# A token tower on one core: folding the first stage's weights at the head, preparing the others behind h(0)

## Chip, cores and metric

One core of a Trainium2 chip. The metric is the device time of one execution in microseconds (us).

## What is computed

Token ids (32 sequences of 512 tokens) are hashed in pairs, and each hash picks a row of 128 values from a table. The row is projected to 256 values; an mLSTM layer and a mixture-of-experts block are added to it, each behind a layer norm. The reference, cut:

```python
ids = hash_ids(token_ids, N_BUCKETS)
h = emb_weight[ids]
h = jnp.einsum('bse,me->bsm', h, proj_weight) * scale
h = h + _L0_attn_ref(_layernorm(h, axis=-1), Wq, Wk, Wv, Wog, Wi, bi, Wf, bf, ln_w, ln_b, Wout)
h = h + _L0_ffn_ref(_layernorm(h, axis=-1), enc_W, ..., ln_g, ln_b)
```

where the attention part projects to q, k, v, gates, runs a gated recurrence over time and projects back with Wout, and the feed-forward part runs encoder, router (top 2 of 8), experts, decoder and a layer norm.

## The kernel before, in words

The host only lays arrays out; the program is one function, `tower`, with one block of code per engine: TensorE (PE, matmuls), VectorE (DVE), ScalarE (ACT), GpSimd (POOL) and SyncE (SP, which only issues DMAs). Engines are synchronised by hand with semaphores: an instruction adds to one when it is done, `wait_ge` holds an engine until one has reached a value.

**Steps and stages.** A sequence b passes through stages named by a letter: g (gather its rows, POOL), h (projection, gates, `h_eT` the first PE transpose of the gathered rows), c (the recurrence in chunks, `c_us` its first product, `W` its decay weights), t (output projection with woutT, `t_y`), f (encoder and router), x (experts, decoder), l (last layer norm and store). `AHEAD` says how far ahead of x, in steps, a stage runs: in step b the stages g of b+3, h of b+2, c of b+1, t and f of b, x of b-1 and l of b-2 are interleaved. `ORDER` lists, engine by engine, the parts of one step in the order in which they are issued; each engine works through its list strictly in that order. `run_all` (line 317) runs the steps -3 to 33. So step -3 only gathers for sequence 0, step -2 runs h(0), step -1 runs c(0) and h(1), step 0 runs t(0), f(0), c(1), h(2), and from step 1 on every stage has work.

**The head.** SP issues the tokens and then 37 loads in a row, all on one semaphore, `loaded` (lines 331 to 347). POOL and DVE hash the ids (lines 432, 433, 661 to 674). PE waits for *all* loads and for the hash, then transposes the hash (line 1050); DVE turns it into indices (676 to 680), and only then can POOL gather (line 444, four gathers per sequence). In the same place everything that is made of the weights is made, on DVE, and waits for `loaded` too (lines 687 to 733): small constants; the projection, scaled and centred, multiplied on PE into all attention weights `wall` (line 1069, the result is `wfold`, and `wfh`, `wfl` are its high and low halves, which h uses for its exact products); sums on PE that fold halves into biases (lines 1055, 1057, 1060); and the casts and splits of encoder, expert, router and decoder weights. PE and ACT wait for the 35th of these (`PREPARED`) before h(0).

**Shared buffers.** The raw expert weight `we1raw` lies in `W`, which c(0) overwrites (SP's loads of W, line 386); the raw `encw` lies in `hid`, `c2sw` in `z`, `wall` and others in `gb`, `wfold` in `sp`. Those are first written by stages f, x and l.

Of the kernel before, what the change touches and what calls it, by code (L numbers as in the profile page):

```python
# [66 lines left out]
def tower(nc, A, out):  # L67
    with ExitStack() as ctx:
# [3 lines left out]
        def sem(name):  # L72
            return ctx.enter_context(nc.semaphore(name))
# [243 lines left out]
        def run_all(name, eng, parts):  # L317


            for b in range(-3, NB + 2):  # L320
                run_step(name, parts, b, b % 2, b // 2)

        NLOADS = 33
# [3 lines left out]
        def _(sp_):  # L327
# [3 lines left out]
            loads = [(ident[:], A["ident"]), (headmask[:], A["headmask"]), (headsel[:], A["headsel"]),  # L331
                     (iota8[:], A["iota8"].broadcast_to((P, E))),
                     (scale[:], A["scale"].broadcast_to((P, 1))), (projT[:], A["projT"]),
                     (wall[:], A["wall"].rearrange("(t p) n -> p t n", p=P)), *((bfi[NH * c:NH * (c + 1)], A["bfi"]) for c in range(NT)),
                     (mixw[:], A["mixw"]), (mixb[:], A["mixb"]),
# [8 lines left out]
                     (lnb[:], A["lnb"].broadcast_to((P, D)))]  # L344
            assert len(loads) == NLOADS + 4
# [184 lines left out]
        def _(act):  # L530
            act.wait_ge(prep, PREPARED)
# [115 lines left out]
            def x_dec(b, u, half, j):  # L647
# [4 lines left out]
            run_all("act", act, {"h_eT": h_eT, "h_proj": h_proj, "h_gates": h_gates, "h_k": h_k, "h_og": h_og,  # L652
                                 "h_sg": h_sg, "h_dc": h_dc, "h_dec": h_dec, "h_ex": h_ex, "c_exp": c_exp, "c_num": c_num, "c_hoT": c_hoT,
                                 "t_xnT": t_xnT, "f_enc": f_enc, "f_route": f_route, "f_top": f_top, "h_qbd": h_qbd,
                                 "x_out": x_out, "x_c2s": x_c2s, "x_dec": x_dec})

        @block.vector
        def _(dve):
# [28 lines left out]
            dve.wait_ge(loaded, LOADED)  # L687
            dve.wait_ge(pconst, 8)
            dve.tensor_copy(chunksel[:].rearrange("q (c h) -> q c h", h=NH), bc1(ident[0:NH, 0:NH], (NH, NT, NH))).then_inc(prep, 1)
            pairs = ident[0:NG, 0:NG].rearrange("q (c h) -> q c h", h=NH)  # L690
            dve.tensor_reduce(chunkmask[:], pairs, mybir.AxisListType.X, ALU.add).then_inc(prep, 1)
            dve.tensor_reduce(chunksum[:], pairs.rearrange("q c h -> q h c"), mybir.AxisListType.X, ALU.add).then_inc(prep, 1)
            dve.tensor_reduce(halfmask[:], ident[:].rearrange("p (r t) -> p r t", t=L), mybir.AxisListType.X, ALU.add).then_inc(prep, 1)
# [15 lines left out]
            dve.tensor_scalar(be1n[:], be1n[:], -1.0, None, ALU.mult).then_inc(prep, 1)
            dve.tensor_scalar(woutT[:], woutT[:], 0.5, None, ALU.mult).then_inc(prep, 1)  # L710
            dve.tensor_scalar(s2cwh[:, :, 0:M], s2cw[:], 0.5, None, ALU.mult)
            dve.tensor_scalar(s2cwh[:, :, M:2 * M], s2cw[:], 0.5, None, ALU.mult).then_inc(prep, 1)
            dve.wait_ge(pprep, 1)
            dve.tensor_scalar(decw[:], decw[:], 0.5, None, ALU.mult).then_inc(prep, 1)
            dve.tensor_tensor(s2cb[:], X[1][:, 0:1], s2cb[:], ALU.add).then_inc(prep, 1)
            dve.tensor_tensor(decb[:], X[2][:, 0:D], decb[:], ALU.add).then_inc(prep, 1)
# [10 lines left out]
            dve.wait_ge(prep, 25)
            dve.tensor_copy(wfh[:], wfold).then_inc(prep, 1)
            dve.wait_ge(prep, 30)
            for dst, src in ((we1, we1raw), (rw1, rw1raw)):  # L730
                dve.tensor_tensor(dst[M:2 * M], src[M:2 * M], dst[M:2 * M].bitcast(F32), ALU.subtract).then_inc(prep, 1)
# [603 lines left out]
```

## Time and profile before

| | us |
|---|---|
| median of 3 runs | 2169.64 (2168.19 to 2171.3) |
| the profiled execution | 2171.87 |
| its span in the profile | 2170.1 |
| PE busy | 2040.9 (94%) |
| DVE busy | 1665.4 (77%) |
| POOL busy | 1054.3 (49%) |
| ACT busy | 962.0 (44%) |

The chain of work that ended last is PE for 74% of the span. Of the span's 40 equal slices (54 us each) PE is busy at 90% or more in all from the fifth to the 38th; the first four show 20, 60, 70 and 80%. Times in the trace count from the span's start; L1050 is line 1050 of the kernel before. PE's matmuls are pipelined and their ends are modelled, so a busy PE is not PE at its peak. "PEclk" is the granted clock as a share of 2.4 GHz; 0.5 is 1.2 GHz.

### The profile page before, as it was taken

How to read it: one execution, taken by the hardware profiler on the slowest of the kernel's cores; microseconds unless marked ns; L12 is line 12 of the kernel's file. 1: busy time of each engine (PE TensorE's matmuls, PEld its weight loads, DVE VectorE, ACT ScalarE, POOL GpSimd, SP SyncE). 2: the span in 40 equal slices, each digit the busy share in tenths (PEclk: the TensorE clock that was granted, in tenths of full speed). 3: DMA queues.
4: the chain of work that ended last, by engine and by line, in shares of the span. 5: the costliest groups of instructions: out<-in, count | busy, mean ns of one | idle time of the engine just before them, and what ended most of it. 6: DMA issues, size and time to landing. Idle time of an engine off the chain costs nothing.

```text
span 2170.1 us, 41928 instructions
## 1 busy us (share of the span) xinstructions
PE 2040.9 (94%) x14243; PEld 1372.1 (63%) x14243; DVE 1665.4 (77%) x4723; ACT 962.0 (44%) x2561; POOL 1054.3 (49%) x1166
## 2 busy tenths in 40 slices
PE   2678999999999999999999999999999999999986
PEld 1455666666666666666676666666666666676552
DVE  3347878888888888888888888888778888888754
ACT  0444454445445444454454444444444454454310
POOL 1444545545654455566545545664454566544312
PEclk8678999999999999999999999999999999999998
DMA  3112222122222211222222122222211222221201
GB/s 96 35 35 74 78 81 69 40 69 84 84 84 74 75 64 43 81 84 84 74 84 69 47 64 84 84 84 74 73 65 43 82 84 84 74 84 57 68 33 41
DMA packets 78276, 151.29 MB, mean 70 GB/s; under 512 B 11624, under 2 KB 62576, under 8 KB 73840
## 3 DMA queue, kind: packets, MB, share of 16 engines
q1 hardware_dynamic: 73968, 140.22, 20.6%
q0 software_dynamic: 4096, 8.40, 1.5%
q8 instruction: 114, 1.87, 0.3%
q14 instruction: 98, 0.80, 0.1%
HBM read 122.38 MB, written 26.21 MB: 68 GB/s over the span
## 4 chain that ended last, share of the span: by engine, by line
PE 74%; POOL 7%; issue 6%; ACT 4%; DVE 3%; DMA 3%; SPq 1%; POOLq 0%; DVEq 0%; ACTq 0%
PE Y L1276 9%; PE Y L1260 8%; PE X L269 6%; PE X L271 6%; PE X L270 6%; PE X L1220 5%; PE Y L1248 5%; PE X L1179 4%; PE Y L1249 4%; PE X L1196 3%; ACT hid L644 3%; PE X L1169 2%; POOL W L487 2%; POOL cbd L500 2%; PE X L1160 2%
## 5 line engine op out<-in xcount | busy, mean ns | idle before, releaser
L1001 DVE SCALAR_TENSOR_TENSOR hid<-Y,be1n,gb 128x512 f32<-128x512 f32 x512 | 368.3, 746 | 75.3 <-PE Y L1249 69.8
L601 ACT ACTIVATE W<-W,acol 128x64 f32<-128x64 f32 x1024 | 255.1, 334 | 258.8 <-POOL W L487 258.6
L453 POOL TENSOR_TENSOR rs<-vareps,mhalf 128x4 f32<-128x4 f32 x32 | 32.3, 1010 | 665.0 <-DVE vareps L759 665.0
L1260 PE MATMUL Y<-hid,we 128*64 128x512 f32 x1024 | 268.4, 613 | 2.3 <-DVE hid L1001 2.3
L1276 PE MATMUL Y<-decw,hid 128*128 128x256 f32 x1024 | 237.5, 385 | 5.0 <-ACT hid L644 1.5
L1248 PE MATMUL Y<-conth,we 128*128 128x512 f32 x512 | 233.9, 457 | 3.9 <-DVE hid L1001 2.1
L1276 PEld LDWEIGHTS Y<-decw,hid 128*128 128x128 f32 x1024 | 189.4, 190 | 38.1 <-ACT hid L644 14.2
L1249 PE MATMUL Y<-contl,we 128*128 128x512 f32 x512 | 202.4, 395 | 0.0
L500 POOL TENSOR_TENSOR cbd<-cst,blockmask 128x264 f32<-128x264 f32 x224 | 192.3, 882 | 12.2 <-PE X L1169 9.4
L1179 PEld LDWEIGHTS X<-vh,W 128*64 128x64 f32 x4096 | 151.9, 143 | 49.4 <-issue 27.9
L608 ACT ACTIVATE num<-X 128x264 f32<-128x264 f32 x128 | 49.5, 386 | 277.1 <-PE X L1179 277.1
L744 DVE COPY kg<-X 128x400 f32<-128x400 f32 x128 | 73.1, 571 | 125.4 <-PE X L271 125.4
L487 POOL TENSOR_TENSOR W<-W,future 128x512 f32<-128x512 f32 x128 | 163.3, 1285 | 7.8 <-DMA W<-gd 7.8
L444 POOL DMA_INDIRECT e<-in_emb,idxs x128 | 137.2, 1072 | 58.3 <-issue 31.0
L1179 PE MATMUL X<-vh,W 128*64 128x33 f32 x4096 | 157.4, 226 | 0.3
L1248 PEld LDWEIGHTS Y<-conth,we 128*128 128x128 f32 x512 | 96.7, 189 | 89.9 <-issue 47.3
L625 ACT ACTIVATE sp<-X,encb 128x512 f32<-128x512 f32 x128 | 88.4, 691 | 138.5 <-PE X L271 138.5
L466 POOL TENSOR_SCALAR vh<-v,rs,rsr 128x256 f32<-128x256 f32 x256 | 141.6, 567 | 7.2 <-POOL rsr L461 7.2
L1196 PE MATMUL X<-woutT,hoT 128*128 128x256 f32 x512 | 124.8, 387 | 0.0
L840 DVE TENSOR_TENSOR W<-X,W 128x512 f32<-128x512 f32 x128 | 87.6, 684 | 42.6 <-ACT W L601 42.3
L1196 PEld LDWEIGHTS X<-woutT,hoT 128*128 128x128 f32 x512 | 95.0, 191 | 38.3 <-issue 25.5
L544 ACT ACTIVATE hh<-X 128x256 f32<-128x256 f32 x128 | 49.0, 383 | 155.9 <-PE X L271 155.6
(239 smaller groups left out, 4625.5 us busy)
## 6 DMA issues: line engine op xcount, KB each, us to landing
gb<-gs SPq DMA_DIRECT2D x32, 2048.0 KB, 7.2
W<-gd SPq DMA_DIRECT2D x128, 256.0 KB, 3.9
out<-z SPq DMA_DIRECT2D x32, 512.0 KB, 2.9
gdec<-dec SPq DMA_DIRECT2D x32, 256.0 KB, 3.2
decT<-gdec SPq DMA_DIRECT2D x32, 256.0 KB, 4.2
e<-in_emb,idxs POOLq DMA_INDIRECT x128, 2.6
W<-in_we SPq DMA_DIRECT2D x2, 512.0 KB
gb<-in_wall SPq DMA_DIRECT2D x1, 784.0 KB
```

Of the source, the lines that this page charges most:

```text
L444: pool.indirect_dma_start(out=e[:, u, c, :], out_offset=None, in_=A["emb"], in_offset=bass.IndirectOffsetOnAxis(ap=idxs[:, u, c:c + 1].bit ...
L466: pool.tensor_scalar(vh[:, r, c, :, 0:DV], v[:, c, :].rearrange("p (h d) -> p h d", d=DV), rs[:, u, c:c + 1], rsr[:, r, c:c + 1], ALU.mult ...
L487: pool.tensor_tensor(r, r, bc1(future[:], (P, NH, L)), ALU.add).then_inc(masked.sem, 1)
L500: pool.tensor_tensor(cbd[:, slot(s)].rearrange("p (g n) -> p g n", n=HW), bc1(cst[:, s - 1], (P, 2, HW)), blockmask[:].rearrange("p h d -> ...
L601: ins = act.activation(W[:, c, h * L:(h + 1) * L], W[:, c, h * L:(h + 1) * L], ACT.Exp, bias=acol[:, c, h:h + 1], scale=-1.0)
L1001: dve.scalar_tensor_tensor(out=hid[:, ch % 4, :], in0=Y[ch % 2][:], scalar=be1n[:, ch:ch + 1], in1=gb[:, ch // 2, :], op0=ALU.max, op1=ALU ...
L1179: ins = mm(X[2][r * L:(r + 1) * L, h * DV1:(h + 1) * DV1], W[:, c, h * L:(h + 1) * L], vh[:, r, c, h, :], start=False, stop=h == NH - 1)
L1196: ins = mm(X[3 + j][:, c * D:(c + 1) * D], hoT[:, k, (2 * j + c) * P:(2 * j + c + 1) * P], woutT[:, k, :], start=k == 0, stop=k == 1)
L1248: mm(Y[ch % 2][:], w, conth[:], start=True, stop=False)
L1249: mm(Y[ch % 2][:], w, contl[:], start=False, stop=True).then_inc(w1_t.sem, 1)
L1260: mm(Y[2][x:x + M, :], we2[:, ch, :], hid[:, ch % 4, :], start=ch == 1, stop=j == NCH // 2 - 1).then_inc(w2_t.sem, 1)
L1276: ins = mm(Y[j][:, c * D:(c + 1) * D], hid[:, k, t:t + P], decw[:, k, :], start=k == 0, stop=k == 3)
```

## The change

The loads are split into three groups. The identity has a semaphore of its own, `ident_in`; then come nine loads on `fold_in` (projT, scale, wall, headmask, headsel and four copies of bfi), then 27 on `loaded`, with iota8 last. PE's transpose of the hash waits for `ident_in`. DVE, after its index work, waits for the nine and runs the folding of wall at once, with the small constants in between (semaphores `fold` and `prep`, nine each); PE keeps only the transposes and the wall product there. PE and ACT begin h(0) after these eighteen.

All else is put behind h(0): in DVE's list `late_experts` (four instructions) between steps -2 and -1 and `late_rest` (fourteen) between steps -1 and 0; in PE's `late_sums`, into PSUM banks Y instead of X, between steps -2 and -1. SP waits for the first four (`LATE1`) before step -1; PE and ACT wait for all eighteen (`LATE`) before step 0. The diff, cut:

```diff
@@ sync: loads @@
-            loads = [(ident[:], A["ident"]), (headmask[:], A["headmask"]), (headsel[:], A["headsel"]),
-                     (iota8[:], A["iota8"].broadcast_to((P, E))),
-                     (scale[:], A["scale"].broadcast_to((P, 1))), (projT[:], A["projT"]),
-                     (wall[:], A["wall"].rearrange("(t p) n -> p t n", p=P)), *((bfi[NH * c:NH * (c + 1)], A["bfi"]) for c in range(NT)),
-                     (mixw[:], A["mixw"]), (mixb[:], A["mixb"]),
+            sp_.dma_start(ident[:], A["ident"]).then_inc(ident_in, 16)
+            first = [(projT[:], A["projT"]), (scale[:], A["scale"].broadcast_to((P, 1))),
+                     (wall[:], A["wall"].rearrange("(t p) n -> p t n", p=P)), (headmask[:], A["headmask"]), (headsel[:], A["headsel"]),
+                     *((bfi[NH * c:NH * (c + 1)], A["bfi"]) for c in range(NT))]
+            for dst, src in first:
+                sp_.dma_start(dst, src).then_inc(fold_in, 16)
+            loads = [(mixw[:], A["mixw"]), (mixb[:], A["mixb"]),
...
@@ sync: steps @@
+            run_all("sync", sp_, parts, -3, -1)
+            sp_.wait_ge(late, LATE1)
+            run_all("sync", sp_, parts, -1)
@@ scalar @@
-            act.wait_ge(prep, PREPARED)
+            act.wait_ge(fold, FOLDED)
+            act.wait_ge(prep, CONSTS)
...
+            run_all("act", act, parts, -3, -1)
+            act.wait_ge(loaded, LOADED)
+            run_all("act", act, parts, -1, 0)
+            act.wait_ge(late, LATE)
+            run_all("act", act, parts, 0)
@@ vector @@
-            dve.wait_ge(loaded, LOADED)
+            dve.wait_ge(consts, 4)
+            dve.wait_ge(fold_in, 16 * 9)
+            dve.wait_ge(ident_in, 16)
             dve.wait_ge(pconst, 8)
...
+            def late_experts():
+                dve.wait_ge(loaded, LOADED)
+                for dst, src in ((we1, we1raw), (rw1, rw1raw)):
+                    dve.tensor_copy(dst[:], src).then_inc(late, 1)
+                dve.wait_ge(late, 2)
+                for dst, src in ((we1, we1raw), (rw1, rw1raw)):
+                    dve.tensor_tensor(dst[M:2 * M], src[M:2 * M], dst[M:2 * M].bitcast(F32), ALU.subtract).then_inc(late, 1)
+
+            def late_rest():
...
+                dve.tensor_scalar(woutT[:], woutT[:], 0.5, None, ALU.mult).then_inc(late, 1)
...
+                dve.wait_ge(late, LATE - 2)
+                for dst, src, high in ((encwl, encwr, encwh), (c2swl, c2swr, c2swh)):
+                    dve.tensor_tensor(dst[:], src, high[:].bitcast(F32), ALU.subtract).then_inc(late, 1)
+                dve.wait_ge(late, LATE)
...
+            run_all("dve", dve, parts, -3, -1)
+            late_experts()
+            run_all("dve", dve, parts, -1, 0)
+            late_rest()
+            run_all("dve", dve, parts, 0)
@@ tensor @@
-            pe.wait_ge(loaded, LOADED)
+            pe.wait_ge(ident_in, 16)
             pe.wait_ge(hashed, 8)
             pe.transpose(X[0][:, 0:P], hf[:], ident[:]).then_inc(hash_t, 1)
...
+            def late_sums():
+                pe.wait_ge(loaded, LOADED)
+                pe.wait_ge(pconst, 6)
...
+            run_all("pe", pe, parts, -3, -1)
+            late_sums()
+            run_all("pe", pe, parts, -1, 0)
+            pe.wait_ge(late, LATE)
+            run_all("pe", pe, parts, 0)
```

**PE, behind h(0).** Before, the last part of h(0) (the transposes of the gates `kg`) is followed by the first products of c(0), `wv` by `kg` and `qbd` by `kT`:

```order
L271 MATMUL X<-eTh,wfl 128x512
L1107 MATMUL X<-cr,chunksum 8x16
L1114 MATMUL X<-mst,chunksel 32x8
L1134 MATMUL X<-ident,ex 128x96
L1136 MATMUL X<-dc,headsel 128x8
L1129 MATMUL X<-ident,kg 128x128 x8
L1154 MATMUL X<-wv,kg 64x132 x4
```

Now:

```order
L1170 MATMUL X<-ident,ex 128x96
L1172 MATMUL X<-dc,headsel 128x8
L1165 MATMUL X<-ident,kg 128x128 x8
L1103 MATMUL Y<-halves,gb 64x1 x8
L1105 MATMUL Y<-decw,halves 128x256 x4
L1107 MATMUL Y<-we,hid 8x64 x16
L1190 MATMUL X<-wv,kg 64x132 x4
L1196 MATMUL X<-qbd,kT 64x256 x4
```

Between the two stand 28 matmuls of `late_sums` (8, 4 and 16), which stood behind the transpose of the hash before; c(0) on PE waits until they are issued.

**DVE, the head.** Before, from the copies of the wall product out of PSUM (`Y`) to the last split before h(0) (`sp` holds wfold):

```order
L722 COPY sp<-Y 128x392
L723 COPY sp<-Y 128x392
L726 CAST we<-W 128x2048
L726 CAST rw<-gb 128x64
L726 CAST encwh<-hid 128x1024
L726 CAST c2swh<-z 128x512
L728 CAST wfh<-sp 128x1040
L731 TENSOR_TENSOR we<-W,we 64x2048
L731 TENSOR_TENSOR rw<-gb,rw 64x64
L733 TENSOR_TENSOR encwl<-hid,encwh 128x1024
L733 TENSOR_TENSOR c2swl<-z,c2swh 128x512
L733 TENSOR_TENSOR wfl<-sp,wfh 128x1040
```

Now, over the same stretch and to the first instruction of h(0), `eTl`:

```order
L727 COPY sp<-Y 128x392
L728 COPY sp<-Y 128x392
L730 CAST wfh<-sp 128x1040
L732 TENSOR_TENSOR wfl<-sp,wfh 128x1040
L765 TENSOR_TENSOR eTl<-X,eTh 128x512
```

The split of the wall product now follows its copies out of PSUM directly; the casts of we1, rw1, encwh and c2swh no longer stand between them.

**DVE, end of step -1.** Now, with `[waits ...]` the semaphores of a row:

```order
L860 SCALAR_TENSOR_TENSOR ex<-G,GF 32x128
L934 SCALAR_TENSOR_TENSOR hoT<-sgT,hoT 128x512 [waits sgT_ok,hwT_ok] x2
L745 TENSOR_SCALAR encb<-encb 128x4
L746 TENSOR_SCALAR c2sb<-c2sb 128x4
L747 TENSOR_SCALAR be1n<-be1n 128x16
L748 TENSOR_SCALAR woutT<-woutT 128x512
L749 TENSOR_SCALAR s2cwh<-gb 128x4x64
L750 TENSOR_SCALAR s2cwh<-gb 128x4x64
L752 CAST encwh<-hid 128x1024
L752 CAST c2swh<-z 128x512
L754 TENSOR_SCALAR decw<-decw 128x1024 [waits pprep]
L755 TENSOR_TENSOR s2cb<-Y,s2cb 128x1
```

Before, the two hoT products were followed at once by the copy of `cst`, the first part of c(1); now fourteen instructions stand there, the first ten of which are shown.

## Rows read from the trace of the kernel before

**Rows 1.** Stretches of the program: busy us (count) per engine, granted clock, DMA.
```profile
core 0: us, PE busy (x) PEld busy (x) DVE busy (x) ACT busy (x) POOL busy (x), PEclk, DMA share, GB/s
...
26.00:47.00 21.00, 10.16 (x68) 7.24 (x69) 15.17 (x43) 0.00 (x0) 4.94 (x5) 0.85 0.05 12
...
47.00:100.00 53.00, 33.36 (x259) 23.17 (x258) 14.98 (x46) 21.64 (x65) 23.48 (x31) 0.58 0.15 36
...
216.00:281.00 65.00, 63.76 (x451) 43.33 (x450) 52.49 (x149) 29.97 (x80) 33.11 (x36) 1.00 0.23 71
```

**Rows 2.** Timeline, 0 to 27 us: start, duration, engine, line; idle before.
```profile
5.97 0.29 DVE L674 TENSOR_TENSOR qbd<-qbd 128x128 f32<-128x128 f32 x1
...
26.19 0.47 PE L1050 MATMUL X<-ident,qbd 128*128 128x128 f32 x1 [26.19 <-DMA lnb<-in_lnb]
```

**Rows 3.** Timeline, 26 to 47 us: gathers, folding, first transpose of embeddings.
```profile
28.73 0.35 DVE L697 TENSOR_SCALAR sp<-gb,scale 128x256 f32<-128x256 f32 x1
...
29.80 0.35 DVE L703 TENSOR_SCALAR gb<-sp,mv 128x256 f32<-128x256 f32 x1
...
33.12 1.26 POOL L444 DMA_INDIRECT e<-in_emb,idxs  x1 [0.30 <-issue]
...
34.47 2.90 PE L1069 MATMUL Y<-gb 128*128 128x392 f32 x8 [1.26 <-DVE gb L719]
...
37.41 0.57 DVE L722 COPY sp<-Y 128x392 f32<-128x392 f32 x1 [2.99 <-PE Y L1069]
...
40.53 0.69 DVE L728 CAST wfh<-sp 128x1040 fp32r<-128x1040 f32 x1
...
45.47 1.23 DVE L733 TENSOR_TENSOR wfl<-sp,wfh 128x1040 fp32r<-128x1040 f32 x1
...
46.76 0.47 PE L1079 MATMUL X<-ident,e 128*128 128x128 f32 x1 [9.39 <-DVE wfl L733]
```

**Rows 4.** DMA of the head: the same view of stretches.
```profile
0.00:9.50 9.50, 0.00 (x0) 0.00 (x0) 1.98 (x8) 0.00 (x0) 2.31 (x14) 1.00 0.45 128
...
14.50:26.20 11.70, 0.01 (x1) 0.01 (x1) 0.00 (x0) 0.00 (x0) 0.00 (x0) 1.00 0.95 242
```

**Rows 5.** View of line L444, all 128 gathers: issue to landing.
```profile
DMA to landing us min/median/max: 2.4/2.6/6.3
```

**Rows 6.** Timeline, 65 to 81 us: end of h(0), start of c(0).
```profile
67.47 0.28 DVE L832 SCALAR_TENSOR_TENSOR ex<-G,GF 32x128 f32<-32x128 f32 x1
...
68.68 1.97 PE L1129 MATMUL X<-ident,kg 128*128 128x128 f32 x8
...
68.95 5.66 SPq L386 DMA_DIRECT2D W<-gd  x4
...
72.75 1.91 POOL L479 TENSOR_TENSOR wv<-v,wq 128x1024 f32<-128x1024 f32 x1
...
74.80 0.72 PE L1154 MATMUL X<-wv,kg 64*64 64x132 f32 x8 [4.15 <-POOL wv L479]
```

**Rows 7.** Summed stretches 38.35 to 39.59 and 41.24 to 43.70: DVE alone.
```profile
sum 3.70, DVE 3.67; mean DVE 1.83
```

**Rows 8.** Timeline, 26 to 47 us: the sums on PE that move.
```profile
27.55 3.41 PE L1057 MATMUL X<-decw,halves 128*128 128x256 f32 x8
...
30.88 1.95 PE L1060 MATMUL X<-we,hid 128*8 128x64 f32 x32
```

**Rows 9.** Summed stretches at 30.33, 32.85, 39.60, 43.71: DVE alone.
```profile
sum 4.95, DVE 4.90; mean DVE 1.23
```

**Rows 10.** Timeline, 119 to 130 us: start of step 0.
```profile
122.23 1.54 DVE L906 SCALAR_TENSOR_TENSOR hoT<-sgT,hoT 128x512 f32<-128x512 f32 x2
...
124.90 2.45 PE L1196 MATMUL X<-woutT,hoT 128*128 128x256 f32 x8
...
128.59 0.46 PE L1154 MATMUL X<-wv,kg 64*64 64x132 f32 x8 [1.25 <-POOL wv L479]
```

**Rows 11.** View of line L466 (vh on POOL), 120 to 126 us.
```profile
L466 POOL TENSOR_SCALAR vh<-v,rs,rsr x8: 547/574/1501, 120.3 to 125.2; 128x256 f32<-128x256 f32 x8
```

More of the change, by code:

```diff
@@ L224, in tower @@
         passed = sem("passed")
+        ident_in = sem("ident_in")
+        fold_in = sem("fold_in")
         loaded = sem("loaded")
+        fold = sem("fold")
+        late = sem("late")
         tok_in = sem("tok_in")
@@ L315, in run_step, with run_all @@
                     parts[part](b + n, (u + n) % 2, half + (u + n) // 2, *arg)
-        def run_all(name, eng, parts):
-            for b in range(-3, NB + 2):
+        def run_all(name, eng, parts, first=-3, last=NB + 2):
+            for b in range(first, last):
                 run_step(name, parts, b, b % 2, b // 2)
-        NLOADS = 33
+        NLOADS = 27
+        LOADED = 16 * NLOADS
+        FOLDED, CONSTS, LATE1 = 9, 9, 4
+        LATE = 18
         block = ctx.enter_context(nc.Block())
@@ L343, in _ @@
                      (decb[:], A["decb"].broadcast_to((P, D))), (lng[:], A["lng"].broadcast_to((P, D))),
-                     (lnb[:], A["lnb"].broadcast_to((P, D)))]
-            assert len(loads) == NLOADS + 4
+                     (lnb[:], A["lnb"].broadcast_to((P, D))),
+                     (iota8[:], A["iota8"].broadcast_to((P, E)))]
+            assert len(loads) == NLOADS
             for dst, src in loads:
@@ L692, in _ @@
             dve.tensor_reduce(chunksum[:], pairs.rearrange("q c h -> q h c"), mybir.AxisListType.X, ALU.add).then_inc(prep, 1)
+            dve.wait_ge(pprep, 1)
+            dve.tensor_copy(projc[:], X[4][:, 0:2 * P].rearrange("p (t n) -> p t n", n=P)).then_inc(fold, 1)
             dve.tensor_reduce(halfmask[:], ident[:].rearrange("p (r t) -> p r t", t=L), mybir.AxisListType.X, ALU.add).then_inc(prep, 1)
@@ L710, in _ @@
[L710 to L716, printed above, removed]
@@ L727, in _ @@
[L727 to L731, printed above, removed]
-            for dst, src, high in ((encwl, encwr, encwh), (c2swl, c2swr, c2swh), (wfl, wfold, wfh)):
-                dve.tensor_tensor(dst[:], src, high[:].bitcast(F32), ALU.subtract).then_inc(prep, 1)
+            dve.tensor_copy(wfold[:, CV:CV + half_w], Y[0][:, 0:half_w]).then_inc(fold, 1)
@@ new lines, in _ @@
+            dve.tensor_copy(wfold[:, CV + half_w:CEND], Y[1][:, 0:half_w]).then_inc(fold, 1)
+            dve.wait_ge(fold, 7)
+            dve.tensor_copy(wfh[:], wfold).then_inc(fold, 1)
+            dve.wait_ge(fold, 8)
+            dve.tensor_tensor(wfl[:], wfold, wfh[:].bitcast(F32), ALU.subtract).then_inc(fold, 1)
+            dve.wait_ge(fold, FOLDED)
+            dve.wait_ge(prep, CONSTS)
+            def late_experts():
[5 more added lines that the diff above has]
+                    dve.tensor_tensor(dst[M:2 * M], src[M:2 * M], dst[M:2 * M].bitcast(F32), ALU.subtract).then_inc(late, 1)
@@ L1064, in _ @@
             ins.then_inc(pprep, 1)
-            pe.wait_ge(prep, 23)
+            pe.wait_ge(fold, 5)
             half_w = (CEND - CV) // 2
@@ L1071, in _ @@
             ins.then_inc(pprep, 1)
-            pe.wait_ge(prep, PREPARED)
+            pe.wait_ge(fold, FOLDED)
+            pe.wait_ge(prep, CONSTS)
+            def late_sums():
+                pe.wait_ge(loaded, LOADED)
+                pe.wait_ge(pconst, 6)
+                for k in range(4):
+                    for x in range(2):
+                        mm(Y[0][x * M:(x + 1) * M, 0:1], s2cw[:, k, :], halves[:, 0:1], start=k == 0, stop=k == 3)
+                for k in range(4):
+                    mm(Y[1][:, 0:D], halves[:], decw[:, k, :], start=k == 0, stop=k == 3)
+                for ch in range(NCH):
+                    ins = mm(Y[2][0:E, 0:M], be1pad[:, ch, :], we2[:, ch, :], start=ch == 0, stop=ch == NCH - 1)
+                ins.then_inc(pprep, 1)
             def h_eT(b, u, half):
```

63 lines of the change are left out of this document (27 added, 36 removed).

## The prediction

> **What bounds the kernel now.** I read the stretches of the program first. From 216 us on, TensorE (PE) is busy 63.76 of 65 us at full clock, and so it stays until the last stages; before 100 us it is not [rows 1]. The change touches no instruction of that steady part, so the whole question is by how much its start moves. The timeline of the head answers what it starts with. The hash of the token ids is done at 5.97 + 0.29 = 6.26 us, and then nothing computes until 26.19 us, when PE, which needs only the identity for its transpose, is released by the landing of the last of all loads, lnb [rows 2]. Behind that come 20.6 us of folding, which end in the first transpose of embeddings, h(0), at 46.76 us [rows 3]. Both stretches lie on the path: PE is idle 9.39 us before that transpose and waits for wfl, the last folded weight.
>
> **Part 1, the head.** Times with a prime (6.3') are those of the changed kernel. The transpose of the hash waits for ident_in alone. It is the third load, so it runs at 6.3' instead of 26.19, and everything that hung on it moves by 19.9 us: the last gather is issued at 33.12 - 19.9 = 13.2', lands 2.6 us after by the median, 6.3 by the longest [rows 5], so by 15.8 to 19.5'.
>
> Folding starts when its nine loads have landed. Up to and with wall the old queue carries 1.14 MB (three 64 KB tiles, 128 KB of projT, 784 KB of wall, 12.5 KB of small ones), and 9.5 us at 128 GB/s are 1.22 MB [rows 4]: wall had landed by 9.5. It is now issued three transfers earlier, with headmask, headsel and four small bfi behind it. DVE has its index work first: the transpose ends at 6.8', and with all that stood between it and the first fold the fold would come at 28.73 - 19.9 = 8.8'; a part of that now stands behind it. Between 6.8 and 9.5 I take 8.5'.
>
> From there the chain is: scale, statistics, subtraction 30.15 - 28.73 = 1.42 us; two PE transposes, one of which took 0.47, 0.75 with hand-overs; the copy of projc, no longer than the 0.57 copy beside it, 0.45; the wall product, 2.90; two copies at 0.57, overlapping, 1.10; wfh 0.69 and wfl 1.23 with hand-overs 2.0 [rows 2, 3]. That is 8.6 us. The product is the uncertain term. It ran at 2.90 us after several us of other matmuls, which now move away; after the 9.39 us idle of PE the stretch from 47 us shows a mean clock of 0.58, so mostly 1.2 GHz [rows 1, 3]. Between 2.90 and twice that, 5.80, I take 5.0, nearer the upper since PE will have been idle. So 10.75 us, and h(0) starts at 8.5 + 10.75 = 19.3', later than the gathers. **Gain 46.76 - 19.3 = 27.4 us.** The bounds are 15.8', when the gathers can have landed, and with the longest terms 9.5 + 11.5 = 21.0'.
>
> The gathers and the other 27 loads now overlap, with the 16 DMA engines 95% busy until 26.2 us [rows 4]. The trace has no gather in such a stretch; the nearest rows are the landings of 2.4 to 6.3 us [rows 5], the far bound is a gather that lands behind all loads, at 26.4'. I take the near one. The Trainium skill (DMA: Bandwidth & Descriptors, Queues, rings and completion order) states that each engine goes round its queues packet by packet, which would let the gathers through and leave the sum as it is; against it stands the fourth case below, 2157.3 us, and no row here shows either under load.
>
> **Part 2, behind h(0).** In the old clock, moved as one by 27.4 us. Three waits are put in front of c(0). (a) DVE is free at 67.75 and casts and splits we1 and rw1, 3.70 us [rows 6, 7]: done at 71.5. SP, which issued the loads of W at 68.95, now waits for that, because W holds the raw we1: +2.55 us for W and for decT queued behind it. (b) PE is done with its transposes at 70.65 and runs the late sums, which took 6.2 us from the end of the transpose at 26.66 to 32.83 [rows 2, 6, 8], to 76.9; the products of c(0) stood at 74.80: +2.1, or +4.0 if the last 1.95 run at half the clock. (c) POOL works at vh and wv up to 74.66, beside DVE, and this is where I weigh a resource that the diff doesn't show. A vh instruction takes 0.55 us; in h(1), beside the two hoT instructions of DVE (1.54 us together, two SBUF inputs), one took 1.501, that is 0.95 more [rows 10, 11]. So POOL stood until both were through. If it stands for all of (a), wv ends at 74.66 + 3.67 = 78.3: +3.6. The waits are parallel, the latest counts: between 2.55 and 4.5 I take **+3.6**.
>
> The Trainium skill (SBUF — State Buffer, section SBUF: two separate sides) says that VectorE and GpSimd share one port pair, locked for a whole instruction by whichever starts first. The 1.501 us agree with it. By that rule POOL may also get in between two DVE instructions and hold DVE; if it did so throughout, the sum would be that of the third case below, 2153.7 us, in place of 2150.0.
>
> **Part 3, before step 0.** DVE ends hoT at 123.77 and then runs the fourteen late instructions, 4.95 us [rows 9, 10], to 128.75. PE waits for all of them before t_y0, which began at 124.90 and took 2.45 us; eight passes of the same shape took 3.41 us at the head, after PE had idled [rows 8], and it will have idled here, so I take 3.4. The next product of c(1), which stood at 128.59, comes at 128.75 + 0.05 + 3.4 = 132.2: +3.6 us; with half a microsecond for DVE and POOL in each other's way **+4.1**. With the 2.45 and no contention it would be +2.7, at full clock some +2.0; if each long DVE instruction also waits for one of POOL's, 0.55 to 1.91 us each, some +7. ACT's new wait costs nothing beyond that: its first work needs masks that POOL makes after the wv that released PE at 128.59.
>
> What is moved off the head and costs nothing: the other constants on DVE (masks, blockmask, bfi) stand in its waits for PE's transposes and for the wall product, beside 5 us; all but three of them lay in the 2.07 us between 26.66 and 28.73, and without that cover they would cost about these. `loaded` lands near 26.2', 14 us before its first user at 67.8 - 27.4 = 40.4'.
>
> **The sum.** -27.4 + 3.6 + 4.1 = -19.7 us. Steady PE work follows without slack, so I expect the end to move by the same. The profiled execution took 2171.87 us, so 2152.2; the median of the three runs is 2.2 us lower, 2169.64, so **2150.0 us**.
>
> **The rivals.**
> - *POOL does not stand in the way and PE finds its full clock early.* For it: the median vh in h(1) took 0.574, and only one was held [rows 11]. Against: that one had long two-input work of DVE beside it, as all of these will. -27.4 - 2.1 (product at 2.90) + 2.55 + 2.0 = -25.0: 2144.7 us.
> - *POOL and DVE take turns* (the third case, with the forecast as the first). Each DVE instruction of (a) and of part 3 waits for a POOL instruction of 0.55 to 1.91 us and SP and PE with it: +4.5 and +7, so -15.9: 2153.7 us. Against: POOL's vh waited for both hoT instructions, not for one.
> - *The gathers land behind the loads* (the fourth case). h(0) starts at 26.7' and the rest stays: -20.1 + 7.7 = -12.4: 2157.3 us. For it: 95% busy engines; against: the landings of 6.3 at most.
> - *The change does not do what it says.* The nine folding loads land only with the mass, at 26.2'. Then h(0) starts at 26.2 + 10.75 = 37.0', a gain of 9.8 that parts 2 and 3 eat up but for 2.1: 2167.5 us. Against: 1.14 MB were through by 9.5.
> - *Slower: PE's clock stays low into the filled stretch.* The place is the first steps with all stages running. Those are filled to 63.76 of 65 us at clock 1.00 [rows 1]; each us of that work done at 1.2 GHz costs one more. The 19.7 us are gone when 19.7 us of such work more than now run at 1.2 GHz, and the kernel is slower by over 0.2% from 24 us on; 30 us would give 2180 us. The new idle before t_y0 speaks for it. Against: low clock has stood only where PE waited (0.58 with 33.36 of 53 us busy) [rows 1].
>
> **How the numbers follow.** A measurement of this kernel can tell about 0.2%, 4.3 us, from no change. Forecast 0.42 (own range 2147 to 2153), no contention 0.20, turns 0.18, late gathers 0.12, no early folds 0.04, low clock 0.04. The first four are faster by over 0.2%: 0.92; the fifth is the same: 0.04; the last is slower: 0.04. The range reaches from just below the no-contention case to past the late gathers, 2143 to 2160; it leaves out the last two and the tails of the bounds.
>
> **What would show it.** Right, if the first PE transpose stands near 6.3 us, h(0) near 19 us with wfl as its releaser, SP's first W load some 2.5 to 4.5 us after its gd landed, c(0)'s first product 3.6 us later against h(0) than now, t_y0 released by the last late instruction, and stretches of the steady part as long as before. Wrong, if h(0) is released by a gather, if vh and wv keep their 0.55 and 1.91 us beside the late work, or if the steady stretches have changed.

## The result, and the profile after

The changed kernel took 2148.17 us (median of four runs, 2144.2 to 2149.69), the kernel before 2170.47 us in the runs beside it (2168.19 to 2171.6): 0.9896 of the time, 95% interval 0.9879 to 0.9913. The forecast was 2150.0 us, range 2143 to 2160. The profiled run took 2148.8 us.

The timeline of the head (columns as in [rows 2]):

```profile
6.58 0.45 PE L1083 MATMUL X<-ident,qbd 128*128 128x128 f32 x1 [6.58 <-DVE qbd L688]
...
9.16 0.35 DVE L705 TENSOR_SCALAR sp<-gb,scale 128x256 f32<-128x256 f32 x1 [0.98 <-DMA bfi<-in_bfi]
...
11.84 4.44 PE L1092 MATMUL Y<-gb 128*128 128x392 f32 x8 [0.52 <-DVE gb L717]
...
16.32 0.57 DVE L727 COPY sp<-Y 128x392 f32<-128x392 f32 x1 [3.55 <-PE Y L1092]
...
18.13 1.24 DVE L732 TENSOR_TENSOR wfl<-sp,wfh 128x1040 fp32r<-128x1040 f32 x1
...
19.42 0.48 PE L1115 MATMUL X<-ident,e 128*128 128x128 f32 x1 [3.15 <-DVE wfl L732]
```

The hash is transposed at 6.58 us in place of 26.19 [rows 2], the first fold runs at 9.16 behind the last small bfi load, and h(0) starts at 19.42 in place of 46.76, still released by wfl [rows 3]. The wall product took 4.44 us in place of 2.90.

The same view around the start of c(0), where [rows 6] show it before:

```profile
40.79 7.46 POOL L474 TENSOR_SCALAR vh<-v,rs,rsr 128x256 f32<-128x256 f32 x8 [0.23 <-POOL rsr L469]
40.82 1.23 DVE L739 CAST we<-W 128x2048 fp32r<-128x2048 f32 x1
...
42.18 2.37 DVE L742 TENSOR_TENSOR we<-W,we 64x2048 fp32r<-64x2048 f32 x1
...
44.80 6.16 SPq L395 DMA_DIRECT2D W<-gd  x4
...
48.28 2.34 PE L1107 MATMUL Y<-we,hid 128*8 128x64 f32 x32
...
49.05 1.91 POOL L487 TENSOR_TENSOR wv<-v,wq 128x1024 f32<-128x1024 f32 x1
...
51.11 0.46 PE L1190 MATMUL X<-wv,kg 64*64 64x132 f32 x8 [0.50 <-POOL wv L487]
```

Three waits stand side by side: SP starts on W at 44.80, the sums end at 48.28 + 2.34 = 50.62, wv at 50.96. The last two lie close together, and wv is named as the releaser of c(0)'s first product. Against the start of h(0) that product stands at 51.11 - 19.42 = 31.69 us, before at 74.80 - 46.76 = 28.04.

And at the start of step 0, [rows 10] before:

```profile
100.57 1.54 DVE L934 SCALAR_TENSOR_TENSOR hoT<-sgT,hoT 128x512 f32<-128x512 f32 x2
...
102.04 0.16 DVE L745 TENSOR_SCALAR encb<-encb 128x4 f32<-128x4 f32 x1
...
106.93 0.73 DVE L760 TENSOR_TENSOR c2swl<-z,c2swh 128x512 fp32r<-128x512 f32 x1
...
107.71 3.38 PE L1232 MATMUL X<-woutT,hoT 128*128 128x256 f32 x8 [4.27 <-DVE c2swl L760]
107.85 1.91 POOL L487 TENSOR_TENSOR wv<-v,wq 128x1024 f32<-128x1024 f32 x1
...
111.02 0.46 PE L1190 MATMUL X<-wv,kg 64*64 64x132 f32 x8
```

t_y0 waits 4.27 us, and what ends that wait is the last late instruction. Last the stretches, to be read against [rows 1]:

```profile
core 0: us, PE busy (x) PEld busy (x) DVE busy (x) ACT busy (x) POOL busy (x), PEclk, DMA share, GB/s
...
19.40:72.00 52.60, 36.02 (x277) 26.31 (x279) 18.54 (x49) 20.65 (x63) 26.48 (x31) 0.63 0.27 72
72.00:125.00 53.00, 34.91 (x245) 25.48 (x245) 30.27 (x94) 19.27 (x58) 29.43 (x33) 0.63 0.15 36
...
190.00:255.00 65.00, 64.66 (x487) 44.02 (x485) 51.69 (x147) 31.89 (x88) 34.19 (x37) 1.00 0.23 71
```

The steady part is as filled as before, at full clock; the first steps run at a mean clock of 0.63, where the kernel before had 0.58 from 47 to 100 us [rows 1].

### The profile page after: what moved, and what is told of

It is laid out like the page before. It is cut to its first block, busy times and chain, and to the rows that moved or that the text cites. A ratio compares the mean times of both kernels' runs of the same rounds, so it can differ in the third digit from the quotient of the medians.

```text
span 2146.6 us, 41934 instructions
## 1 busy us (share of the span) xinstructions
PE 2043.9 (95%) x14243; PEld 1376.6 (64%) x14243; DVE 1667.1 (78%) x4723; ACT 961.7 (45%) x2561; POOL 1060.1 (49%) x1166
## 4 chain that ended last, share of the span: by engine, by line
PE 75%; issue 6%; POOL 6%; DVE 4%; DMA 4%; ACT 4%; SPq 0%; POOLq 0%; DVEq 0%; ACTq 0%
PE Y L1312 9%; PE Y L1296 8%; PE X L273 6%; PE X L275 6%; PE X L274 6%; PE X L1256 5%; PE Y L1284 5%; PE X L1215 5%; PE Y L1285 4%; PE X L1232 4%; ACT hid L653 3%; PE X L1205 3%; PE X L1196 2%; DMA gd<-G 2%; POOL cbd L508 2%
## 5 line engine op out<-in xcount | busy, mean ns | idle before, releaser
L474 POOL TENSOR_SCALAR vh<-v,rs,rsr 128x256 f32<-128x256 f32 x256 | 146.4, 586 | 7.2 <-POOL rsr L469 7.2
L273 PE MATMUL X<-wfh,eTh 128*128 128x512 f32 (+1 forms) x256 | 109.9, 429 | 7.9 <-DVE eTl L765 4.3
```

The costliest lines, as they stand in the source:

```text
L273: mm(dst, wh, xh, start=start, stop=False)
L474: pool.tensor_scalar(vh[:, r, c, :, 0:DV], v[:, c, :].rearrange("p (h d) -> p h d", d=DV), rs[:, u, c:c + 1], rsr[:, r, c:c + 1], ALU.mult ...
```

## The experiments

The table gives, from each kernel's timeline, the start of h(0), the first product of c(0) and h(1)'s transposes counted from it, the first product of c(1) counted from h(1), and h(2)'s transposes and the time.

| kernel | h(0) | c(0) | h(1) | c(1) | h(2) at | time |
|---|---|---|---|---|---|---|
| before | 46.76 | 28.0 | 51.6 | 30.3 | 151.1 | 2170.5 |
| changed | 19.42 | 31.7 | 55.1 | 36.5 | 130.9 | 2148.2 |
| ident_alone | 46.07 | 28.0 | 51.5 | 30.3 | 151.0 | 2171.2 |
| undo_deferral | 33.69 | 27.6 | 51.4 | 32.4 | 140.8 | 2163.4 |
| no_sp_wait | 20.01 | 31.9 | 54.8 | 36.5 | 130.8 | 2148.6 |
| experts_moved | 20.41 | 30.2 | 50.5 | 37.1 | 129.8 | 2149.4 |
| sums_moved | 19.77 | 31.8 | 53.8 | 36.8 | 131.6 | 2154.3 |
| both_moved | 21.46 | 28.2 | 52.2 | 34.7 | 128.0 | 2154.2 |
| wout_first | 20.18 | 31.9 | 53.8 | 33.3 | 129.3 | 2151.1 |
| rest_moved | 21.35 | 31.2 | 54.7 | 30.5 | 129.0 | 2150.2 |
| warm_head | 19.20 | 30.0 | 51.7 | 36.9 | 129.1 | 2148.9 |
| all_moved | 18.32 | 26.6 | 48.3 | 32.5 | 122.9 | 2141.6 |
| warm_all | 17.55 | 26.3 | 45.5 | 33.7 | 115.7 | 2133.8 |
| fill_only | 19.33 | 30.1 | 48.2 | 34.5 | 118.7 | 2138.2 |

Times of the nine kernels from ident_alone to warm_head are one run each (2169.5 to 2172.1 us for the kernel before beside them). From the sixth sequence's first transpose to the end, where the code is the same, the traces have 1825.0 to 1835.9 us. So one run's time cannot tell 3 us, and these kernels are judged by their first steps.

### The two halves of the head

**ident_alone**, the kernel before with

```diff
+sp_.dma_start(ident[:], A["ident"]).then_inc(ident_in, 16)
-pe.wait_ge(loaded, LOADED)
+pe.wait_ge(ident_in, 16)
 pe.transpose(X[0][:, 0:P], hf[:], ident[:]).then_inc(hash_t, 1)
+pe.wait_ge(loaded, LOADED)
```

> The kernel before with one edit: the identity has a semaphore of its own and TensorE transposes the hash without waiting for the other loads; the folds still wait for all loads. Theory: the gathers were never what h(0) waited for, so only the index work that stood between the last load (26.19 us) and the first fold (28.73 us) leaves the path: h(0) starts 1.5 to 2.5 us earlier, at about 44.9 us in place of 46.76, with wfl still its releaser, and the time falls by about 2 us. Rival: the late gathers held the head; then h(0) comes up to 19.9 us earlier.

A miss: 0.7 us, not 1.5 to 2.5, and no gain in the time. The gathers were early indeed, but what the index work frees on VectorE isn't on the path. Its timeline:

```profile
30.20 1.95 PE L1064 MATMUL X<-we,hid 128*8 128x64 f32 x32
...
33.78 2.90 PE L1073 MATMUL Y<-gb 128*128 128x392 f32 x8 [1.26 <-DVE gb L722]
...
46.07 1.12 PE L1083 MATMUL X<-ident,e 128*128 128x128 f32 x4 [9.39 <-DVE wfl L736]
```

In the old order PE's sums (30.88 us there, 30.20 here [rows 8]) stand ahead of the transposes of projTc, and the wall product moves only as far as they do, from 34.47 to 33.78. Early folds, and sums out of their way, make the 27.3 us; the early identity is needed for them and alone worth nothing.

**undo_deferral**, the changed kernel with late_experts and late_rest called on VectorE behind the folds, and late_sums on TensorE ahead of h(0):

```diff
+late_experts()
+late_rest()
 run_all("dve", dve, parts, -3, -1)
-late_experts()
 run_all("dve", dve, parts, -1, 0)
-late_rest()
...
+late_sums()
 run_all("pe", pe, parts, -3, -1)
-late_sums()
```

> The changed kernel with the deferral undone: late_experts, late_rest and late_sums stand behind the folds and ahead of h(0), on VectorE and on TensorE. The folds stay early. Theory: TensorE waits for the last load at 26.2 us, the sums take 6.2 us or more, so h(0) starts at 33 to 37 us in place of 19.4; behind it c(0) and t_y0 cost nothing, as in the kernel before (first product of c(0) 28.0 us after h(0), h(2)'s transposes 104.3 us after h(0) in place of 111.5). Sum: 14 to 17.5 us lost ahead of h(0), 7.2 won behind it, so 7 to 10 us slower than the changed kernel, 2155 to 2158 us. Rival: what the late work costs behind h(0) is as much as what it frees, and the time stays at 2148.

h(0) stands at 33.69, behind the sums, and c(0) again 27.6 us after it. So of the 27.3 us the early folds bring 13.1 and the deferral 14.3:

```profile
31.51 2.25 PE L1107 MATMUL Y<-we,hid 128*8 128x64 f32 x32
...
33.69 0.66 PE L1115 MATMUL X<-ident,e 128*128 128x128 f32 x4
...
111.19 1.54 DVE L934 SCALAR_TENSOR_TENSOR hoT<-sgT,hoT 128x512 f32<-128x512 f32 x2
...
117.55 0.46 PE L1190 MATMUL X<-wv,kg 64*64 64x132 f32 x8
```

With nothing late ahead of step 0 the first product of c(1) comes 117.55 - 112.73 = 4.82 us after the end of hoT, as before the change (128.59 - 123.77 = 4.82 [rows 10]); in the changed kernel it is 111.02 - 102.11 = 8.91. Yet from h(1) to h(2) this kernel takes 55.7 us in place of 52.8 before.

At h(2) the deferral is worth 140.8 - 130.9 = 9.9 us, at the upper end of what was expected. The one run was 14.6 us longer than the changed kernel's profiled one, outside what was expected; 5.3 of these lie in the part with the same code (1832.9 against 1827.6 us).

### What holds c(0)

**no_sp_wait** puts the raw we1 into hid (and encw, be1pad into h2), so that SP need not wait:

```diff
-we1raw = W[:, :, :].rearrange("p a b -> p (a b)")
+we1raw = hid[:, :, :].rearrange("p h s -> p (h s)")
...
-sp_.wait_ge(late, LATE1)
```

> The changed kernel with the raw we1 loaded into hid, and the raw encw and be1pad into h2, so that W is free from the start and SyncE's wait for the four late instructions falls away. Theory (VectorE's late casts hold GpSimd's vh and wv): the first load of W is issued about 2.5 to 3.2 us earlier against h(0), 22.2 in place of 25.4 us, and nothing else moves: the first product of c(0) stays 31.7 us after the start of h(0), h(1)'s transposes 55.1 us. Rival (SyncE's wait is the cost): both come up to 2.5 us earlier. Time 2146 to 2149 by the theory.

```profile
43.08 5.60 SPq L395 DMA_DIRECT2D W<-gd  x4
...
51.93 0.46 PE L1189 MATMUL X<-wv,kg 64*64 64x132 f32 x8 [0.29 <-POOL wv L486]
```

W is loaded 23.1 us after h(0) in place of 25.4, and the product stays at 31.9: beside the other two waits SP's costs nothing. No run has it alone.

**experts_moved** and **sums_moved** start from that kernel and move one of the other two:

```diff
-late_experts()
+extra["dve"][(-1, "c_p", 3)] = late_experts
```

```diff
-late_sums()
+extra["pe"][(-2, "h_q")] = late_sums_a
+extra["pe"][(-1, "c_us", 1)] = late_sums_b
```

(`extra` names a step and a part, ahead of which the function runs; late_sums_a are the s2c and decw sums, late_sums_b those of be1.)

> As the kernel with the raw we1 in hid, and late_experts moved on VectorE from ahead of step -1 to ahead of c_p3 of that step, where VectorE was idle 6.46 us; late_sums stay on TensorE ahead of c(0). Theory: with nothing on VectorE beside them GpSimd's eight vh take 4.4 us in place of 7.5 and wv ends 27.9 us after the start of h(0) in place of 31.5; but the sums of TensorE end 31.2 us after h(0), so the first product of c(0) moves only from 31.7 to about 31.3 us: two waits of the same length stood side by side. Rival (the casts alone cost the time): the first product comes 28.0 us after h(0), 3.6 us earlier. Second rival (the length of vh doesn't come from VectorE): vh stays at 7.5 us.

```profile
41.08 4.42 POOL L476 TENSOR_SCALAR vh<-v,rs,rsr 128x256 f32<-128x256 f32 x8 [0.23 <-POOL rsr L471]
...
46.31 1.91 POOL L489 TENSOR_TENSOR wv<-v,wq 128x1024 f32<-128x1024 f32 x1
48.75 1.95 PE L1109 MATMUL Y<-we,h 128*8 128x64 f32 x32
50.63 0.46 PE L1192 MATMUL X<-wv,kg 64*64 64x132 f32 x8
```

With no cast beside them the eight vh take 4.42 us in place of 7.46; wv is done at 48.22, and PE is still at its sums. The first product follows them, 30.2 us after h(0), a microsecond earlier than expected.

> As the kernel with the raw we1 in hid, and the late sums moved on TensorE: the s2c and decw sums into h(0) ahead of h_q, where TensorE stood idle 2.6 us, the be1 sums behind the first products of c(0), ahead of c_us1. late_experts stay on VectorE ahead of c(0). Theory (GpSimd held by VectorE's casts): wv still ends 31.5 to 31.8 us after the start of h(0), and the first product of c(0) stays 31.7 to 32 us after it. Rival (TensorE's sums are the cost): it comes 28 to 29 us after it.

```profile
41.26 7.48 POOL L476 TENSOR_SCALAR vh<-v,rs,rsr 128x256 f32<-128x256 f32 x8 [0.23 <-POOL rsr L471]
...
51.60 0.72 PE L1194 MATMUL X<-wv,kg 64*64 64x132 f32 x8 [7.51 <-POOL wv L489]
```

Now PE idles 7.51 us and waits for wv: 31.8 us, nothing won. **both_moved** has both edits:

> The moves of the two kernels experts_moved and sums_moved together: nothing late is left between h(0) and c(0). Theory: neither wait alone is worth more than 1.5 us, both together are worth all of part 2: the first product of c(0) stands 28.0 us after the start of h(0), as in the kernel before (28.05), 3.6 us earlier than in the changed kernel, and h(1)'s transposes 50 to 51.6 us after it in place of 55.1. Rival (a third wait stands behind the two): the first product stays above 29.5 us.

28.2 us: all of part 2 is back, where one edit alone brought 1.5 us or nothing. Its h(1) came 52.2 us after h(0), a little later than expected; the be1 sums now stand in c(0). That this kernel starts h(0) at 21.46 is another matter:

```profile
18.77 1.24 DVE L734 TENSOR_TENSOR wfl<-sp,wfh 128x1040 fp32r<-128x1040 f32 x1
...
21.46 0.87 PE L1119 MATMUL X<-ident,e 128*128 128x128 f32 x3 [4.54 <-issue]
```

wfl was done at 20.01. The only other thing that this transpose waits for is the gathers: of the gathers' 128 packets, 32 went after 18.1 us, as the view of the DMA queues has it for 18.1 to 26 us:

```profile
q0 software_dynamic: 32, 0.07, 3.9%
```

In the changed kernel all had gone by then, in rest_moved again 32 had not (h(0) at 21.35).

### What holds step 0

**wout_first** halves woutT first and lets t_y0 wait for that alone:

```diff
+extra["pe"][(0, "t_xnT")] = lambda: pe.wait_ge(late, LATE)
-pe.wait_ge(late, LATE)
+pe.wait_ge(late, LATE1 + 1)
 run_all("pe", pe, parts, 0)
```

> The changed kernel with the halving of woutT first among late_rest, and TensorE waiting ahead of step 0 for that one instruction only, for the rest ahead of t_xnT of step 0. Theory (of the step-0 cost, the wait of t_y0 is one half and GpSimd held beside VectorE the other): t_y0 starts within 1 us of the end of hoT, about 5 us earlier than now, but wv of c(1) still ends about 11.6 us after vh began, so the first product of c(1) comes only 1.0 to 1.5 us earlier against h(1) (35.0 to 35.5 us after the start of h(1) in place of 36.5). Rival (only the wait of t_y0 costs): it comes 4 to 5 us earlier, at 32 us.

```profile
100.59 2.46 PE L1235 MATMUL X<-woutT,hoT 128*128 128x256 f32 x8
105.22 1.91 POOL L490 TENSOR_TENSOR wv<-v,wq 128x1024 f32<-128x1024 f32 x1
107.27 0.72 PE L1193 MATMUL X<-wv,kg 64*64 64x132 f32 x8 [4.22 <-POOL wv L490]
```

t_y0 comes at once, takes 2.46 us, and then PE idles 4.22 us for wv. Counted from h(1) the product is 3.2 us earlier, between the two forecasts; but vh began 2.1 us earlier against h(1) too, at another clock, and from rsr, the instruction ahead of vh, to the end of wv it is 11.57 us as in the changed kernel. The wait of t_y0 itself is worth the other 1.1 us.

**rest_moved** moves all of late_rest:

```diff
+extra["dve"][(-1, "h_eT")] = late_rest
 run_all("dve", dve, parts, -1, 0)
-late_rest()
```

> The changed kernel with all fourteen instructions of late_rest moved on VectorE from ahead of step 0 into step -1, between c_p3 and h_eT, where VectorE stood idle some 5 us and GpSimd had nothing to do. Theory: GpSimd's vh of c(1) is no longer held, wv ends 8.6 us after vh begins, as in the kernel before, in place of 11.6; t_y0 starts within 0.5 us of the end of hoT; the first product of c(1) comes about 32.5 us after the start of h(1) in place of 36.5, 4 us earlier; h(1) itself is delayed by at most 0.5 us. Of the 4 us up to 2.6 may be given back, since the changed kernel found full clock on TensorE right behind this wait (110.8 to 121 us). Rival: the fourteen instructions delay h(1) by what they take, 5 us, and nothing is won.

```profile
76.69 0.69 DVE L763 TENSOR_TENSOR c2swl<-z,c2swh 128x512 fp32r<-128x512 f32 x1
...
77.71 0.69 DVE L768 TENSOR_TENSOR eTl<-X,eTh 128x512 fp32r<-128x512 f32 x1 [0.34 <-ACT eTh L548]
...
98.18 5.47 POOL L477 TENSOR_SCALAR vh<-v,rs,rsr 128x256 f32<-128x256 f32 x8 [0.21 <-POOL rsr L472]
...
106.52 0.46 PE L1193 MATMUL X<-wv,kg 64*64 64x132 f32 x8 [1.24 <-POOL wv L490]
```

The fourteen instructions are through at 77.38, and eTl still waits for ACT, so h(1) loses nothing. From rsr to the end of wv it is 8.61 us again (8.59 before), and c(1) starts 30.5 us after h(1), as before the change (30.3); from h(1) to h(2) it is 52.9 us in place of 56.4.

### The clock

**warm_head** is the changed kernel with 46 products in PE's waits whose result nobody reads:

```diff
+def warm(n):
+    for _ in range(n):
+        mm(Y[2][:, P:2 * P], halves[:], halves[:], start=True, stop=True)
...
+warm(10)
 pe.wait_ge(ident_in, 16)
```

> The changed kernel with 46 extra 128x128 products of a constant tile on TensorE, whose result nobody reads, put into its waits of the head: 10 ahead of the hash transpose, 12 behind it, 2 behind the transposes of projTc, 12 behind the wall product, 10 behind h(0)'s transposes. Theory (the wall product was long because TensorE had idled): the product takes about 2.9 us in place of 4.4 to 5.6, wfl ends at about 17.9 us, and then the gathers are late next: the last gather packet went at about 18.1 us in the changed kernel, so h(0) starts at 18.4 to 19.0 us, released by no folding instruction. h(0)'s projections run at full clock, and the first product of c(0) stands at 48 to 49.5 us in place of 51.1. Rival (the idle time before is not what sets the clock): the product stays at 4.4 us or above and h(0) at 19.4 or later.

```profile
11.46 2.90 PE L1100 MATMUL Y<-gb 128*128 128x392 f32 x8
...
16.21 1.24 DVE L732 TENSOR_TENSOR wfl<-sp,wfh 128x1040 fp32r<-128x1040 f32 x1
...
19.20 0.63 PE L1124 MATMUL X<-ident,e 128*128 128x128 f32 x4 [2.15 <-issue]
```

The wall product takes 2.90 us, wfl is done at 17.45, and h(0) starts only 0.2 us earlier than in the changed kernel, since now the gathers are what is late. Their last packet went at the same time in both kernels (none is left after 18.1 us), so by this estimate folds and gathers ended within about 0.2 us of each other in the changed kernel.

**all_moved** puts all the moves together, with these fillers, and sends the 13 large loads behind the gathers:

```diff
 for dst, src in small:
     sp_.dma_start(dst, src).then_inc(loaded, 16)
+sp_.wait_ge(gathered[0], 16 * NT)
 for dst, src in large:
     sp_.dma_start(dst, src).then_inc(loaded, 16)
```

> The changed kernel with every cost that was found moved: raw we1 in hid (no wait on SyncE), late_experts ahead of c_p3 and late_rest ahead of h_eT of step -1, the be1 sums ahead of c_us1, the 46 filling products of warm_head, and the 13 large loads issued only when the first gathers have landed, the small ones ahead of that. Theory: the gathers have the DMA engines for themselves and land by 16 us, wfl releases h(0) at about 17.9 us; the first product of c(0) stands 26 to 28 us after it, h(1)'s transposes at about 68.5 us (74.5 in the changed kernel), h(2)'s at 119 to 122 (130.9). The steady part differs by 2 or 3 us from run to run, so 2138 to 2142 us. Rival (the gain of the first steps is taken back in the steady part): 2146 us or more with h(2) as early.

Four runs, 2137.54 to 2145.38 us, median 2141.6: 0.9867 of the kernel before, interval 0.9846 to 0.9888. h(0) at 18.32 is released by wfl, h(1) stands at 66.6 us, h(2) at 122.9, 8 us earlier than in the changed kernel. (The 12 fillers behind the hash ended 0.8 us late, so that h(0) missed 17.9.) Its mean clock is still low; two rows of the view of stretches, columns as above:

```profile
20.00:95.00 75.00, 52.60 (x375) 38.66 (x375) 41.23 (x122) 30.86 (x91) 34.86 (x45) 0.66 0.28 72
95.00:170.00 75.00, 61.85 (x403) 44.04 (x405) 38.06 (x122) 30.92 (x91) 33.48 (x44) 0.72 0.23 71
```

**warm_all** adds fillers in PE's waits of steps -2 to 0, by a list of places and counts:

```diff
+for at, n in ((-2, "h_q"), 6), ((-2, "h_k"), 2), ((-2, "h_ex"), 5), ((-1, "c_us", 3), 4), ...
+    extra["pe"][at] = lambda n=n: warm(n, X[3])
```

> As all_moved, with 84 more filling products in TensorE's waits of the steps -2, -1 and 0 (1 to 9 in each wait of 0.6 us or more). Theory: the low clock of the first 170 us comes from these waits, about 100 us of them at 1.2 GHz; with the waits filled most of that runs at 2.4 GHz, h(3)'s transposes come 5 to 12 us earlier than in all_moved, and the time is 2128 to 2137 us. Rival (the products only delay what stands behind them, or the clock doesn't follow): the same as all_moved or up to 5 us more.

Counted out they are 92, not 84. Five runs, median 2133.76 us: 0.9828, interval 0.981 to 0.9846. h(3) comes at 177.3 us in place of 186.1. The same two rows:

```profile
20.00:95.00 75.00, 59.12 (x486) 46.34 (x485) 40.86 (x122) 30.96 (x92) 37.92 (x51) 0.89 0.30 78
95.00:170.00 75.00, 67.53 (x553) 48.47 (x553) 46.40 (x135) 31.54 (x97) 37.85 (x44) 0.95 0.22 65
```

**fill_only** has the fillers and no move:

> The changed kernel with nothing moved: late_experts, late_sums, late_rest and SyncE's wait stay where they are, the loads too. Added are filling products alone: the 46 of warm_head and 90 in the waits of steps -2, -1 and 0, at nearly the places of warm_all. It separates the clock from the moves. Theory (the two gains are of different things and add up: all_moved against the changed kernel 6.6 us, filling the steps on top of it 7.8 us): the first product of c(0) still comes about 29.5 us after h(0), t_y0 still waits for late_rest, the low clock between 19 and 169 us shrinks from some 106 us to about 50, and the time is 2138 to 2143 us. Rival (filling only pays once the waits are moved): 2146 us or more.

Five runs, median 2138.2 us: 0.9846, interval 0.9827 to 0.9864.

```profile
20.00:95.00 75.00, 58.31 (x484) 46.33 (x482) 38.94 (x120) 32.57 (x93) 38.60 (x45) 0.87 0.25 64
95.00:170.00 75.00, 66.17 (x531) 48.32 (x533) 44.76 (x132) 31.50 (x97) 39.85 (x48) 0.95 0.22 65
```

In the changed kernel these two stretches stand at 0.61 and 0.69:

```profile
20.00:95.00 75.00, 51.59 (x346) 37.38 (x344) 30.84 (x93) 25.59 (x77) 30.12 (x36) 0.61 0.19 49
95.00:170.00 75.00, 56.14 (x370) 41.96 (x369) 45.30 (x145) 33.16 (x91) 39.48 (x49) 0.69 0.23 67
```

Low clock ahead of 170 us shrinks from 105.8 to 27.3 us, further than expected, and that alone is worth 10 us; c(0) comes at 30.1 and t_y0 keeps its wait for late_rest. From fill_only to warm_all the moves and the late large loads bring 3.0 us at h(2) and 4.4 us in the medians; the intervals of the two times overlap, so this part is not shown clear of the noise.

## Why the prediction was right

**The head: -27.4 forecast, 46.76 - 19.42 = 27.34 measured.** Two terms were off, and it is luck that they cancel: the first fold ran at 9.16 where 8.5 was taken, the wall product took 4.44 where 5.0 was; the rest of the chain took 5.8 us, as summed (10.75 - 5.0). In the eight kernels whose head was not filled and whose folds are early the product took 4.41 to 5.59 us, so 5.0 was well taken, and that h(0) came within 0.1 us of the sum is chance. The bounds 2.90 and 5.80 held the product in every kernel, and warm_head shows that the idle time before it makes the difference. One sentence was right by little: h(0) starts "later than the gathers", by about 0.2 us. The near bound for a gather's landing, 2.4 to 6.3 us, was reached in warm_head, where PE was released 6.3 us after the last gather's issue (12.92 to 19.20), and was too short in both_moved and rest_moved, with 7.9 and 7.8 us. The case "gathers land behind the loads" (2157.3 us) is refuted in its size, a start at 26.7, and came in part: 1.4 us in both_moved. The Trainium skill (DMA: Bandwidth & Descriptors, Queues, rings and completion order) has each engine go round its queues packet by packet. That agrees with gathers that go through among the loads, and doesn't make them free of them: in all_moved, where only the small loads went beside them, PE no longer waited for them.

**c(0): +3.6 forecast, +3.65 measured.** POOL's wait ended last, as worked out: SP +3.2 (25.38 us after h(0), 22.19 before; forecast 2.55), the sums +3.2 (31.2 us; forecast 2.1 to 4.0), POOL's wv +3.6. The term for POOL is composed otherwise than the prediction put it: not held for all of the 3.67 us, but 7.46 - 4.42 = 3.04, and vh began 0.61 us later against h(0). Two of the eight vh were held, to 1.62 us beside the cast of 1.23 us and to 2.62 us beside an instruction of 2.37 us with two SBUF inputs. The Trainium skill (SBUF — State Buffer, SBUF: two separate sides) has the two engines share a pair of ports that whichever starts first keeps for its whole instruction. experts_moved agrees: without the casts the eight take 4.42 us. On who starts first the rows agree less: by the recorded starts (40.79 and 40.82) the first vh began ahead of its cast and was held all the same. Of the turns that VectorE would have to wait by that rule (2153.7 us) little is seen: the four instructions took 3.87 us from first to last, 0.17 more than 3.70.

**Step 0: +4.1 forecast, 8.91 - 4.82 = 4.09 measured from the end of hoT to c(1)'s first product.** The terms hold: from hoT's end late_rest took 5.55 us where 4.95 and half a microsecond were taken, t_y0 3.38 where 3.4 was. In undo_deferral and rest_moved, with nothing late there, it is 4.82 us again. What the prediction didn't list is a second wait beside that of t_y0: GpSimd was held too, and wout_first shows that with t_y0 early wv still holds the product back, 7.79 us after hoT. From h(1) to h(2), over which the sum adds up, it is 56.39 - 52.76 = 3.63, and that this is near 4.1 is luck. The way from h(1) to the end of hoT took 27.61 us in place of 25.47, at a mean clock of 0.56 in place of 0.70, and undo_deferral has the same 27.62 at 0.56 without anything late behind h(0). The way from c(1)'s first product to h(2) took 19.88 us in place of 22.47: there the mean clock is 0.75 in both, and PE idled 4.3 us in place of 6.4. That GpSimd had run ahead while PE waited, with wv done 1.3 us before that product where it was 0.1, would explain it, but isn't shown.

**The sum: -19.7 forecast, 151.07 - 130.89 = 20.18 measured at h(2), 22.3 in the medians.** The last 2 us are not in the steps that were argued: the distance is 19.5 at the fourth sequence and 21.9 at the sixth, behind two steps that ran at full clock in both kernels, and the rest lies in the part whose length differs by up to 11 us between kernels with the same code there, so no cause can be given for it.

**The rivals.** "POOL does not stand in the way and PE finds its full clock early" (2144.7 us) didn't come: vh was held, and the mean clock was 0.63. "The change does not do what it says" fell with the first fold at 9.16. "Slower" needed 19.7 us more of filled work at low clock; ahead of the sixth sequence low clock took 105.8 us, 10.2 more than before (95.6), none of it behind 169 us. What the prediction didn't see is its size the other way: the low clock, which lay in the trace before too (0.58 [rows 1]), was worth nearly half as much as the whole change.

## What to carry to other kernels

Where several engines wait side by side for work that was put in one place, taking out one brings little (1.5 us or nothing of 3.6 here): sum each engine's own end, and move all that lie close to the latest. Put one-time work on VectorE where GpSimd has nothing to do, not merely where VectorE is idle. Look at the granted clock of the stretches that are not filled: 136 products without use in TensorE's waits brought 10 us, more than the moves did on top of them.

## What was not expected of the hardware

- A gather of 64 KB, 2.6 us by the median and 6.3 at most in the trace before, took 6.3 us beside bulk loads in warm_head, and nearly 8 in both_moved and rest_moved, from issue until PE was released. In warm_head no gather packet went after 18.1 us, and PE was released at 19.20, so a good microsecond of it lies behind the last packet.
- 136 products without use, in waits of 0.6 us and more, raised the mean granted clock of 20 to 95 us from 0.61 to 0.87, and of 95 to 170 us from 0.69 to 0.95.
- From the sixth sequence's transposes to the last sequence's, at full clock throughout and with the same code, the kernels took from 1624.8 to 1633.6 us, and one step from 62.1 to 65.8. Nothing here settles why.
